# Layer-norm moments by bn_aggr, a shorter inverse root, and a later turn of the routed rows

### Which function is being tuned?

```python
def _layernorm(x, axis=-1, eps=1e-05):
    m = jnp.mean(x, axis=axis, keepdims=True)
    v = jnp.var(x, axis=axis, keepdims=True)
    return (x - m) / jnp.sqrt(v + eps)

x = x + _L0_attn_ref(_layernorm(x), ...)          # retention with per-head RMS norm
x = x + _L0_xattn_ref(_layernorm(x), ctx, ...)    # depooling, its own RMS norm of the layer norm
x = x + _L0_ffn_ref(_layernorm(x), ...)           # 8 experts, 2 of them per token
x = x + _L1_attn_ref(_layernorm(x), ...)          # long convolution by Fourier transforms
x = x + _L1_xattn_ref(ctx, _layernorm(x), ...)    # masked attention, 8 heads
x = x + _L1_ffn_ref(_layernorm(x), ...)           # layer norm inside, 8 experts, 2 per token
```

### What does the change do?

`pair_moments` gets mean and variance from one bn_aggr per tile in place of seven operations on the columns; the added epsilon (or both of `twice`) is one operation. `rsqrt` makes its first guess in one operation in place of two, and takes one cubic and one Newton step in place of three Newton steps. In the first stage TensorE turns the routed rows after the second half of the scores.

```diff
 def rsqrt(vec, steps, out, v, tmp):
-    steps.done(vec.tensor_scalar(tmp.bitcast(I32), v.bitcast(I32), 1, None, ALU.logical_shift_right))
-    steps.wait()
-    steps.done(vec.tensor_scalar(out.bitcast(I32), tmp.bitcast(I32), -1.0, RSQRT_MAGIC, ALU.mult, ALU.add))
-    for _ in range(3):
+    def do(ins):
+        steps.done(ins)
         steps.wait()
-        steps.done(vec.tensor_tensor(tmp, out, out, ALU.mult))
-        steps.wait()
-        steps.done(vec.scalar_tensor_tensor(out=tmp, in0=tmp, scalar=-0.5, in1=v, op0=ALU.mult, op1=ALU.mult))
-        steps.wait()
-        steps.done(vec.scalar_tensor_tensor(out=out, in0=tmp, scalar=1.5, in1=out, op0=ALU.add, op1=ALU.mult))
+
+    do(vec.tensor_scalar(out.bitcast(I32), v.bitcast(I32), -0.5, RSQRT_MAGIC, ALU.mult, ALU.add))
+    do(vec.tensor_tensor(tmp, out, out, ALU.mult))
+    do(vec.tensor_tensor(tmp, tmp, v, ALU.mult))
+    do(vec.scalar_tensor_tensor(out=tmp, in0=tmp, scalar=-10.0 / 3.0, in1=tmp, op0=ALU.add, op1=ALU.mult))
+    do(vec.scalar_tensor_tensor(out=out, in0=tmp, scalar=5.0, in1=out, op0=ALU.add, op1=ALU.mult))
+    do(vec.tensor_tensor(tmp, out, out, ALU.mult))
+    do(vec.scalar_tensor_tensor(out=tmp, in0=tmp, scalar=-27.0 / 1024.0, in1=v, op0=ALU.mult, op1=ALU.mult))
+    steps.done(vec.scalar_tensor_tensor(out=out, in0=tmp, scalar=9.0 / 16.0, in1=out, op0=ALU.add, op1=ALU.mult))

 def pair_moments(core, vec, steps, cols, out, minus, twice, signal):
...
-    steps.done(vec.tensor_tensor(mean, raw[:, cols, 1], raw[:, cols, 4], ALU.add))
-    steps.done(vec.tensor_tensor(diff, raw[:, cols, 1], raw[:, cols, 4], ALU.subtract))
-    do(vec.tensor_tensor(var, raw[:, cols, 2], raw[:, cols, 5], ALU.add))
-    steps.done(vec.tensor_scalar(mean, mean, -0.5, None, ALU.mult))
-    steps.done(vec.tensor_scalar(var, var, 1.0 / D, 0.0 if twice else LN_EPS, ALU.mult, ALU.add))
-    do(vec.scalar_tensor_tensor(out=diff, in0=diff, scalar=0.25, in1=diff, op0=ALU.mult, op1=ALU.mult))
-    do(vec.tensor_tensor(var, var, diff, ALU.add))
-    if twice:
-
-        do(vec.tensor_scalar(var, var, 1.0 + LN_EPS, LN_EPS * LN_EPS, ALU.mult, ALU.add))
+    for t in range(cols.start, cols.stop):
+        steps.done(vec.bn_aggr(both[:, t, :], raw[:, t, :]))
+    steps.wait()
+    do(vec.tensor_scalar(var, both[:, cols, 1], 1.0 + LN_EPS if twice else 1.0,
+                         LN_EPS * LN_EPS if twice else LN_EPS, ALU.mult, ALU.add))
     rsqrt(vec, steps, r, var, tmp)
     steps.wait()
-    vec.tensor_tensor(minus[:, cols], mean, r, ALU.mult).then_inc(signal, 1)
+    vec.scalar_tensor_tensor(out=minus[:, cols], in0=both[:, cols, 0], scalar=-1.0, in1=r, op0=ALU.mult,
+                             op1=ALU.mult).then_inc(signal, 1)

             for i in range(PAIRS):
                 make_scores(i, 0)
-                if i >= 2:
-                    turn_routed(i - 2)
                 if i:
                     make_kernel(i - 1, 7)
                 make_scores(i, 1)
+                if i >= 2:
+                    turn_routed(i - 2)
                 make_o(i)
```

More of the change, by code:

```diff
@@ L131, in __init__ @@
         self.raw = self.sb(ctx, "raw_stats", [P, NT, 6])
+        self.both = self.sb(ctx, "moments", [P, NT, 2])
         self.got_loaded = [self.sem(f"got_loaded{q}") for q in range(PAIRS)]
@@ L259, in ln_buffers @@
     def ln_buffers(self, ctx, name):
-        st = {k: self.sb(ctx, f"{name}_{k}", [P, NT]) for k in ("mean", "diff", "v", "r", "tmp")}
+        st = {k: self.sb(ctx, f"{name}_{k}", [P, NT]) for k in ("v", "r", "tmp")}
         return st
@@ L271, in pair_moments @@
 def pair_moments(core, vec, steps, cols, out, minus, twice, signal):
-    raw = core.raw
-    mean, diff, var, r, tmp = (out[k][:, cols] for k in ("mean", "diff", "v", "r", "tmp"))
+    raw, both = core.raw, core.both
+    var, r, tmp = (out[k][:, cols] for k in ("v", "r", "tmp"))
     def do(ins):
```

### What did one profiled run look like?

The page is one execution under the profiler, slowest core; times in us unless marked ns, Lnnn a source line. Parts: engine busy times, 40 slices in busy tenths (PEclk is TensorE's granted clock), DMA queues, the critical chain, the costliest instruction groups (busy, mean ns, idle before and its releaser), DMA issues.

```text
span 711.9 us, 11157 instructions
## 1 busy us (share of the span) xinstructions
PE 536.0 (75%) x3380; PEld 394.7 (55%) x3380; DVE 401.4 (56%) x1277; ACT 286.0 (40%) x669; POOL 197.3 (28%) x189
## 2 busy tenths in 40 slices
PE   3599867744428998068995899898985699999980
PEld 1276564634317887025773557676763366666650
DVE  5457878795643433336824838758346355555545
ACT  2738582725204654023222064361612155554540
POOL 1112404434253555153222000122141223323230
PEclk9859999866558999579997689998866799999995
DMA  8810001200022322792000000000030311111106
GB/s 262 251 40 1 1 0 57 57 0 31 15 75 61 84 83 65 240 381 100 1 1 0 1 1 1 8 25 20 12 113 7 74 35 46 38 45 42 42 27 177
DMA packets 45039, 44.88 MB, mean 63 GB/s; under 512 B 8141, under 2 KB 40031, under 8 KB 44255
## 3 DMA queue, kind: packets, MB, share of 16 engines
q1 hardware_dynamic: 34903, 31.14, 14.7%
q0 software_dynamic: 4544, 9.35, 4.1%
q10 hardware_dynamic: 5536, 3.68, 1.8%
HBM read 31.77 MB, written 12.38 MB: 62 GB/s over the span
## 4 chain that ended last, share of the span: by engine, by line
PE 40%; DVE 9%; ACT 3%; DMA 3%; POOL 2%; issue 2%; SPq 0%; POOLq 0%; DVEq 0%; ACTq 0%
PE psum L1911 5%; PE psum L1925 5%; PE psum L1912 5%; PE psum L1724 3%; PE psum L1918 2%; PE psum L1661 2%; PE psum L1628 2%; PE psum L1693 2%; DVE conv_idft L2125 2%; PE psum L1734 2%; PE psum L1618 1%; PE psum L1763 1%; DVE x L2398 1%; PE psum L1667 1%; PE psum L1751 1%
## 5 line engine op out<-in xcount | busy, mean ns | idle before, releaser
L2438 POOL DMA_INDIRECT slot_rows<-xat_xn_all,xat_slot_i x32 | 30.8, 961 | 137.4 <-DVE xat_slot_i L2195 128.8
L2444 POOL DMA_INDIRECT outputs<-xat_xn,xat_kT x39 | 37.3, 958 | 97.3 <-DVE xat_xn L2388 97.3
L1995 ACT ACTIVATE arena<-psum 128x512 f32<-128x512 f32 x64 | 32.9, 611 | 63.5 <-PE psum L1724 63.2
L1294 POOL DMA_INDIRECT outputs<-first_o,arena x39 | 37.3, 957 | 38.1 <-DVE first_o L1227 38.1
L2377 DVE TENSOR_SCALAR arena<-psum 128x512 f32<-128x512 f32 x39 | 27.0, 692 | 29.8 <-PE psum L1911 29.8
L2087 ACT ACTIVATE arena<-arena 128x512 f32<-128x512 f32 x39 | 24.6, 631 | 45.3 <-DVE arena L2377 45.3
L2382 DVE TENSOR_TENSOR arena<-arena,psum 128x512 f32<-128x512 f32 x39 | 26.9, 688 | 27.2 <-ACT arena L2087 27.2
L2125 DVE TENSOR_REDUCE conv_idft<-psum 128x4 f32<-128x1024 f32 x32 | 37.4, 1210 | 8.2 <-PE psum L1693 7.9
L1925 PE MATMUL psum<-ffn_down,arena 128*128 x312 | 41.4, 276 | 0.6 <-DVE xat_xn L2388 0.6
L1911 PE MATMUL psum<-ffn_up,xat_qT 128*128 x78 | 40.9, 607 | 0.0
L1912 PE MATMUL psum<-ffn_up,xat_qT 128*128 x78 | 40.4, 600 | 0.0
(11 more groups left out here) (390 smaller groups left out, 1367.1 us busy)
## 6 DMA issues: line engine op xcount, KB each, us to landing
ffn_up<-in_ffn_up SPq DMA_DIRECT2D x1, 4096.0 KB, 15.1
arena<-slot_rows SPq DMA_DIRECT2D x39, 64.5 KB, 1.8
xat_kT<-slot_rows SPq DMA_DIRECT2D x39, 64.5 KB, 1.8
dep_ctx<-in_ctx SPq DMA_DIRECT2D x1, 2048.0 KB, 8.7
arena<-outputs SPq DMA_DIRECT2D x8, 256.0 KB, 6.8
arena<-outputs ACTq DMA_DIRECT2D x8, 256.0 KB, 5.1
ffn_down<-in_ffn_down SPq DMA_DIRECT2D x1, 2048.0 KB, 18.8
arena<-in_blank SPq DMA_DIRECT2D x2, 967.5 KB, 4.6
```

The costliest lines, as they stand in the source:

```text
L1294: pool.indirect_dma_start(out=outputs_d, out_offset=bass.IndirectOffsetOnAxis(ap=row[:, n % ROW_LANES, D:D + 1].bitcast(U32), axis=0), in_ ...
L1995: act.activation(prob[:, s, hd, :, :], bank[RING[n % 4]].rearrange("p (a t) -> p a t", a=2), ACT.Exp, scale=XD ** -0.5).then_inc(probs_rea ...
L2438: pool.indirect_dma_start(out=rows_d, out_offset=bass.IndirectOffsetOnAxis(ap=slot_i[:, k, t:t + 1], axis=0), in_=xn_all[:, k, t, :], in_o ...
L2444: pool.indirect_dma_start(out=outputs_d, out_offset=bass.IndirectOffsetOnAxis(ap=row[:, n % ROW_LANES, D:D + 1].bitcast(U32), axis=0), in_ ...
```

### How fast was the old version?

| | |
|---|---|
| time, median of 3 runs (lowest to highest) | 712.04 us (706.07 to 712.64) |
| profiled execution: time, span | 713.85 us, 711.9 us |
| busy: TensorE, VectorE, ScalarE, GpSimd | 536.0, 401.4, 286.0, 197.3 us |
| granted TensorE clock, mean of the span | 0.847 |
| VectorE busy, 100 to 120 us and 140 to 160 us | 17.73 and 18.12 of 20 us |
| TensorE busy, the same stretches | 14.31 and 9.05 of 20 us |
| VectorE busy, 360 to 440 us and 440 to 500 us | 45.54 of 80 and 40.66 of 60 us |
| TensorE busy, the same stretches | 67.63 of 80 and 55.67 of 60 us |

### What was expected?

VectorE was taken to bound the first stage, where the change acts. First-stage moments and inverse roots 7, later turn 3, second stage 2: 12 us less, so 700 us, range 691 to 709.

### Did it help?

Run time went down by 1.0%.

The changed kernel takes 704.63 us (median of 20 runs, 697.20 to 711.69) against 711.15 us for the kernel before in the same sessions (20 runs, 706.07 to 717.70). The ratio is 0.9899, 95% interval 0.9873 to 0.9926: 1.0% faster, about 7 us.

A forecast was written before the change was run, and what follows sets the result against it.

The forecast's parts named there:

- The price of the new operations: On VectorE, a bn_aggr priced as one more tiny operation, some 197 ns a step; saves 1.0 or 1.2 us a call.
- A call on four tiles at the end of the second stage: The last routed moments of the second stage, on the chain of waits, were to give 1.2 us.
- the twelve-tile call: Second-stage moments call on twelve tiles, between 375.3 and 379.5 us, on the chain; it was to cost 0.6 us more.
- Two thirds of VectorE's 11 us in the four rounds reach the end, 7 us: First stage: shorter moments and inverse roots save VectorE 11 us over four rounds; two thirds counted, since VectorE also idles.
- The later turn gives about 3 us: First stage: turning routed rows holds TensorE 4 to 5 us in each of two rounds; moved, it gives about 3 us.
- The way to the other side: First stage: later turn delays copy_routed and ScalarE's queue about 4 us a round, bn_aggr takes 400 ns: 718 us; slower, 0.05.
- TensorE's chain hides the rest: Outside the counted terms, VectorE's remaining savings were to stay hidden behind TensorE's chain and give nothing.
- the conv moments may give 1.5 us: In the second stage, the shorter convolution moments were to give possibly 1.5 us.

### Why was the prediction right in direction and too large by two fifths?

The forecast was 700 us, 12 us less, from 691 to 709; measured were 704.63 us and a ratio of 0.9899 (0.9873 to 0.9926), about 7 us less. **The cause of the gain is the shorter moments and inverse root: alone they gave a ratio of 0.993 (0.9893 to 0.9967), 5.0 us, and the later turn alone 1.000 (0.9965 to 1.0035), no gain that shows.** How the gain divides between the moments and the inverse root was not tried.

- *The price of the new operations* was near for a call on four tiles and too high for one on twelve. The forecast took a bn_aggr for one more tiny VectorE operation of about 197 ns a step; four of them take 0.39 us, twelve 0.90 us. The seven operations that they replace were priced at 197 ns each too, and took 0.89 us together (532.98 to 533.87 us before). A call on four tiles at the end of the second stage went from 3.47 to 2.40 us, 1.07 saved of the 1.2 forecast; the twelve-tile call, forecast to grow by 0.6 us, fell from 3.30 to 2.87. VectorE's busy time fell by 18.2 us.
- *Two thirds of VectorE's 11 us in the four rounds reach the end, 7 us*: about right for the first stage, without the turn. With the moments alone the time from the first to the last routed moments of the first stage fell from 95.9 to 89.8 us, by 6.1; it holds three of the four rounds' savings, 8.4 us at the forecast's prices. At the end of the kernel it was less: with the second stage the sum had 9 us for the moments, and alone they gave 5.0 (2.3 to 7.6). Where the rest went is not shown.
- *The later turn gives about 3 us*: this is the step that failed; alone it gave 0.0 us (2.5 either way). The wait it was to remove did fall (VectorE's wait for the second half of the scores, from 3.06 to 0.80 us in round 2 and from 3.40 to 1.32 in round 3). But VectorE's next need, the squares of the retention's output, was no earlier, and it then stood 2.88 and 3.80 us for them. The forecast counted the wait and did not ask what VectorE would meet next. There were two things. ScalarE reaches the squares 13.1 us after the routed moments, with normalising, two table loads (1.28 us each), decays and sixteen kernel powers (4.8 us) in a queue without a gap; before the change VectorE came to the squares 0.7 us after they were ready in round 2 and 1.0 us in round 3, and that was all that there was to gain. And TensorE made the outputs that are squared at a granted clock of 0.51 and 0.50 (1.2 GHz) in 10 us instead of at 0.92 and 1.00 in 6. Before the change it had gone through a low clock of 3.4 and 3.5 us almost wholly ahead of them. Four filler matmuls a round, which no result needs, kept the clock at 1.00 through the outputs of both rounds and left a wait of 2.6 us, ScalarE's; with twelve of the sixteen powers left out as well the waits were gone, and the first to the last routed moments took 83.6 us, where the changed kernel took 93.0 and the filler alone 89.7.
- *The way to the other side*: it named the right queue (powers and squares on ScalarE) for the wrong reason. The forecast's rival had the later turn delay ScalarE's copy of the turned rows and all behind it, to 718 us. It did not: ScalarE comes to that copy at 95.4 us in round 2, and the turned rows had been ready since 93.0. The queue simply was as long as before.
- *TensorE's chain hides the rest; the conv moments may give 1.5 us*: no gain was seen there. The time from the first convolution moments to the twelve-tile call was 81.6 us before and 82.8 and 81.6 us in two traces of the changed kernel.

Two things stay open. In the traces the turn makes the first stage's part from the first to the last routed moments longer (93.0 us with it, 89.8 without, both with the new moments), yet the timed ratios do not show that it costs anything (0.9899 with it, 0.993 without, intervals overlapping). Nor did the shortest first stage show at the end: with filler and fewer powers it was 83.6 us, and the median time 702.12 us, against 89.7 and 701.26 with the filler alone. One execution's remainder varies by more: from the second-stage attention's second moments to its last ones the eight traces take 118.5 to 126.3 us, in the order of the granted clock. The three traces that come to it first, at 397.6 to 399.1 us, all take 126.3 us; but one takes 118.5 from 400.5 us on, and the kernel before 125.4 from 410.8 us on. Whether an earlier start itself costs clock there, and so takes back a gain of the first stage, is not shown. Here is that stretch of TensorE in the changed kernel, in its first and its second trace:

```profile
409.00:527.50 118.50, 109.74 (x1011) 0.95 0.09 27
```

```profile
403.30:526.10 122.80, 114.03 (x1011) 0.91 0.08 26
```

and in the kernel with the moments alone:

```profile
399.10:525.40 126.30, 118.12 (x1011) 0.87 0.08 25
```

This is why the two spans, 711.9 and 703.4 us, must not be subtracted to explain the gain: 6.9 us of their 8.5 lie in this stretch (125.4 us before, at a clock of 0.89), and the last moments are only 1.1 of that. Open also is what moves the clock. That the outputs behind the later turn run at 1.2 GHz was seen in seven of eight rounds in four traces without filler, in none of four with filler, and in none of four with the early turn, where the granted clock was 0.92 in one round and 1.00 in the other three. But with the early turn the clock fell too, in three of the four rounds, and was back for the outputs or soon after they began. So in these traces the order of TensorE's work mostly decided which work met the low clock; why it came back after about 3.5 us there, and not in 10 us of outputs, was not tried.

### What carries over to other kernels?

When a wait is to be removed, ask what the freed engine needs next and when that is ready now: the slack there is all that the removal can give (here 0.7 and 1.0 us of 3). A chain of tiny VectorE operations, each waiting on the last, is worth shortening for its own sake, and independent small operations next to each other cost far less than links of a chain. Where one trace has an engine's clock at two levels, take a second trace of the same kernel before the difference of two spans is explained.

### What did the runs show of the hardware?

Twelve bn_aggr on [128, 6] in a row, none waiting on another, took 0.90 us, 75 ns each, while an operation on [128, 4] that waits on the one before it costs about 200 ns (164 ns and the gap).

TensorE ran the same outputs, 128x64 matmuls, at 276 ns each (the median before) at 2.4 GHz and at 421 ns (the median after) at 1.2 GHz; four 128x512 matmuls more a round gave 275 ns. Being busy did not by itself bring the clock back: it stayed at 0.51 while TensorE was busy for 10.00 of 10.00 us. The Trainium skill's page "TensorE: Matmul & The Clock Gate" (section "HAM oscillation — how this bites in real kernels") has it that idle gaps of TensorE are what drops its clock. The traces agree in direction: ahead of the second scores, or of the turned rows where these come first, TensorE waited 0.76 to 4.64 us in the twelve rounds traced without filler, and in ten of them its clock fell behind that wait, before the outputs ended; with filler it waited at most 0.39 us there, and the clock fell in none of four. They do not show that the gap is all that counts, since the clock stayed up behind one wait of 0.76 and one of 2.38 us.

A table load took 1.28 us, and ScalarE's next instruction started 1.29 us after the load had (137.22 to 138.51 us). The Trainium skill's page "ScalarE: Activation LUTs" (section "What ACT_TABLE_LOAD costs") gives about 1283 ns for the load, which agrees, and about 1380 ns for a drain with it, which no row here shows.
